# The low fp16 parts of the experts' gated products move from VectorE to GpSimd, and every down product runs as three fp16 passes

## What was changed

GpSimd gets a loop of its own that subtracts the high part from `hT` and writes the low part, for all 136 steps. ScalarE casts in every step, every down product is three fp16 passes, the parts have four buffers (`HR`) instead of two, `hT` is freed by the subtraction, and the multiply that scaled the fp32 down weights is gone.

```diff
-        hh = sb4("hh", [P, 2, CH], F16)
-        hl = sb4("hl", [P, 2, CH], F16)
+        hh = sb4("hh", [P, HR, CH], F16)
+        hl = sb4("hl", [P, HR, CH], F16)
...
-                ch(dve.tensor_scalar(wd_flat, wd_flat, w_scale[:, 2:3], None, ALU.mult))
...
             def _(pe):
-                    if whole(j):
-                        pe.wait_ge(h_done, j + 1)
-                        pe.matmul(ps_f[c % 2][:], wd[:, e, :], hT[:, j % HR, :], start=(e == 0), stop=(e == EP)) \
-                            .then_inc(down_done, 1)
-                    else:
-                        pe.wait_ge(low_done, splits(j) + 1)
-                        product(ps_f[c % 2][:], wd_h, e, hh[:, splits(j) % 2, :], hl[:, splits(j) % 2, :],
-                                start=(e == 0), stop=(e == EP)).then_inc(down_done, 1)
+                    pe.wait_ge(low_done, j + 1)
+                    product(ps_f[c % 2][:], wd_h, e, hh[:, j % HR, :], hl[:, j % HR, :],
+                            start=(e == 0), stop=(e == EP)).then_inc(down_done, 1)
...
             def _(act):
                 def high(j):
-                    if whole(j):
-                        return
-                    n = splits(j)
                     act.wait_ge(h_done, j + 1)
-                    if n >= 2:
-                        before = next(i for i in range(j - 1, -1, -1) if splits(i) == n - 2 and not whole(i))
-                        act.wait_ge(down_done, before + 1)
-                    act.copy(hh[:, n % 2, :], hT[:, j % HR, :]).then_inc(high_done, 1)
+                    if j >= HR:
+                        act.wait_ge(down_done, j - HR + 1)
+                    act.copy(hh[:, j % HR, :], hT[:, j % HR, :]).then_inc(high_done, 1)
...
+            @block.gpsimd
+            def _(pool):
+                for j in range(NJ):
+                    pool.wait_ge(high_done, j + 1)
+                    pool.tensor_tensor(hl[:, j % HR, :], hT[:, j % HR, :], hh[:, j % HR, :], ALU.subtract).then_inc(low_done, 1)
+
             @block.vector
             def _(dve):
-                def low(j):
-
-                    if whole(j):
-                        return
-                    n = splits(j)
-                    dve.wait_ge(high_done, n + 1)
-                    dve.tensor_tensor(hl[:, n % 2, :], hT[:, j % HR, :], hh[:, n % 2, :], ALU.subtract).then_inc(low_done, 1)
-
...
-                    if j:
-                        low(j - 1)
...
                     if j >= HR:
-                        dve.wait_ge(down_done, j - HR + 1)
+                        dve.wait_ge(low_done, j - HR + 1)
...
-                low(NJ - 1)
```

More of the change, by code:

```diff
@@ L1696, in experts @@
             LATE = 2
[L1698 to L1704, removed]
             @block.sync
```

## The computation

```python
# _L1_ffn_ref: 32 routed experts of width 64, a shared one of width 128
topk_idx, topk_w = _gate(x, gate_w, gate_bias)          # 8 of 32 experts a token
g = jnp.einsum('th,eih->eti', x, expert_gate)
u = jnp.einsum('th,eih->eti', x, expert_up)
outs = jnp.einsum('eti,ehi->eth', jax.nn.silu(g) * u, expert_down)
...
final = (gathered * topk_w[:, :, None]).sum(1)
shared = _mlp(residuals, shared_gate, shared_up, shared_down)
return final.reshape(orig_shape) + shared
```

## Baseline

| | before |
|---|---|
| time, median of 3 | 1962.47 us |
| profiled execution: time, span | 1962.59 us, 1960.8 us |
| PE busy | 1483.6 us, 76% |
| ACT busy | 1458.0 us, 74% |
| DVE busy | 805.8 us, 41% |
| POOL busy | 41.1 us, 2% |
| in 1760 to 1800 us: PE, DVE, ACT, POOL busy | 40.00, 36.00, 23.18, 0.00 us |

### Profiler output for the unedited kernel

How to read it: one execution, slowest core, us unless ns; L and a number is a source line. 1 busy time by engine, 2 the same in 40 slices (tenths; PEclk the granted TensorE clock), 3 DMA queues, 4 the chain that set the end, 5 groups by cost and what they waited for, 6 DMA issues and landing times. The chain is left out here.

```text
span 1960.8 us, 29063 instructions
## 1 busy us (share of the span) xinstructions
PE 1483.6 (76%) x9484; PEld 567.9 (29%) x9484; DVE 805.8 (41%) x1901; ACT 1458.0 (74%) x1943; POOL 41.1 (2%) x111
## 2 busy tenths in 40 slices
PE   2499999999996699999999963581526044999993
PEld 1322222222223222222222212361216042444441
DVE  5701111111117311111111126555748875999895
ACT  4599999999995699999999955353687232555554
POOL 2200000000002000000000000000000000000000
PEclk9899999999998899999999986695768556999997
DMA  2011111111100011111111110000000005755541
GB/s 60 24 28 31 28 32 31 28 31 27 32 19 20 25 32 28 28 34 27 32 27 29 31 60 17 11 1 15 1 0 0 0 0 86 154 119 125 127 89 43
DMA packets 128735, 75.28 MB, mean 38 GB/s; under 512 B 73520, under 2 KB 111152, under 8 KB 128304
## 3 DMA queue, kind: packets, MB, share of 16 engines
q1 hardware_dynamic: 128688, 74.74, 16.0%
HBM read 40.63 MB, written 2.62 MB: 22 GB/s over the span
## 5 line engine op out<-in xcount | busy, mean ns | idle before, releaser
L708 ACT ACTIVATE prob<-ps_s 128x1024 f32<-128x1024 f32 x1024 | 975.2, 1023 | 38.2 <-PE ps_s L636 27.9
L651 PE MATMUL ps_o<-prob,vts 128*32 128x512 f32 x4096 | 548.3, 607 | 0.2
L636 PE MATMUL ps_s<-qts,kts 64*128 64x512 bf16 x2048 | 401.2, 389 | 65.9 <-ACT prob L708 33.4
L636 PEld LDWEIGHTS ps_s<-qts,kts 64*128 64x128 bf16 x2048 | 97.7, 93 | 584.2 <-ACT prob L708 547.5
L731 DVE RECIPROCAL rec<-ps_t 128x8 f32<-128x8 f32 x64 | 13.3, 208 | 596.1 <-PE ps_t L669 596.1
L1795 ACT ACTIVATE silu<-p_g,g_scale 128x512 f32<-128x512 f32 x136 | 93.4, 686 | 109.8 <-PE p_g L1726 109.7
L723 DVE COPY stack<-ps_o 128x512 f32<-128x512 f32 x64 | 44.3, 692 | 293.2 <-PE ps_o L651 293.2
L651 PEld LDWEIGHTS ps_o<-prob,vts 128*32 128x32 f32 x4096 | 80.7, 108 | 119.3 <-issue 117.2
L1827 DVE TENSOR_TENSOR sw<-silu,wb 128x512 f32<-128x512 f32 x128 | 88.1, 688 | 42.7 <-ACT silu L1795 23.8
L669 PE MATMUL ps_t<-sel_sb,stack 128*128 128x34 f32 x512 | 103.8, 288 | 1.8 <-DVE stack L723 1.8
L1836 DVE SCALAR_TENSOR_TENSOR hT<-p_u,h_scale,sw 128x512 f32<-128x512 f32 x128 | 95.5, 746 | 0.9
(11 more groups left out here) (286 smaller groups left out, 1658.3 us busy)
## 6 DMA issues: line engine op xcount, KB each, us to landing
wb<-w_by_expert SPq DMA_DIRECT2D x64, 512.0 KB, 7.8
kts<-KTa SPq DMA_DIRECT2D x128, 128.0 KB, 2.0
qts<-QT SPq DMA_DIRECT2D x64, 128.0 KB, 2.0
vts<-V SPq DMA_DIRECT2D x128, 32.0 KB, 2.0
xs<-in_x SPq DMA_DIRECT2D x4, 512.0 KB, 6.0
xslot<-xn SPq DMA_DIRECT2D x32, 64.0 KB, 1.9
out<-xs SPq DMA_DIRECT2D x4, 512.0 KB, 3.2
wg<-in_wg SPq DMA_DIRECT2D x1, 1088.0 KB, 5.1
```

Of the source, the lines that this page charges most:

```text
L636: last = pe.matmul(ps_s[:, 2 * (x % 2) + i, :], kts[rows, kt * P:(kt + 1) * P], qts[rows, r, :], start=True, stop=True)
L651: mm = pe.matmul(ps_o[VW * j:VW * (j + 1), r, :], vts[:, kt, :], prob[:, 2 * slot + j // 2, 512 * i:512 * (i + 1)], start=(kp == 0), stop= ...
L708: act.activation(prob[:, x % RING, :], ps_s[:, 2 * (x % 2):2 * (x % 2) + 2, :].rearrange("p a n -> p (a n)"), ACT.Exp).then_inc(exp_done[x ...
```

## Forecast, written ahead of the run

TensorE at full clock was taken to bound the expert loop, VectorE close behind; afterwards a chain through GpSimd. 13 us more for 136 steps, less 1.35 for a removed multiply, gave 1973 us, range 1951 to 1990.

## Measured

About level: a run takes 0.38% more time than it did.

The changed kernel took 1968.36 us, the median of six runs (1963.42 to 1969.29), beside 1960.49 us before, also of six (1956.14 to 1962.85). The ratio is 1.0038, with a 95% interval of 1.002 to 1.0056: slower by 0.4%. The profiled execution has a span of 1967.3 us, 6.5 us more than before.

A forecast was written before the change was run, and what follows sets the result against it.

The forecast's parts named there:

- the loop's 13 us: Expert loop: a step of 2.09 us, 0.095 us more for each of 136 steps, makes the kernel 13 us slower.
- 2.98 + X: Expert loop: time of two steps, from silu, hand-overs, cast, three down passes and the GpSimd subtraction X.
- the step of 2.09 us: Expert loop: length of one step after the change, with the GpSimd subtraction taken as 1.2 us.
- X: Time of the GpSimd subtraction of one step, taken as 1.2 us from the pace of GpSimd's copies.
- The most that X may be: Expert loop: two steps stay under 3.88 us of TensorE passes only if the GpSimd subtraction takes at most 0.9 us.
- The chain itself: Expert loop: p_g products, silu, cast, GpSimd subtraction and three down passes go around in two steps, 2.98 us plus the subtraction.
- more buffers don't help: Expert loop: more buffers don't shorten the chain, since TensorE takes a down product two steps late as before.

## Afterwards

### Why the prediction came out right in size and not in cause

The prediction gave 1973 us and a slower kernel, because a subtraction on GpSimd would lengthen the loop by 13 us. (13 less 1.35 on 1962.47 us is 1974, so the 1973 is 1 us short of its own sum.) The kernel is slower, 1968.4 beside 1960.5 us, ratio 1.0038 (1.002 to 1.0056), but for another reason. That the time fell close is luck: the loop's 13 us did not come, and a cost of 5.6 us that the prediction didn't have came in their place.

**The main cause is a delay of 5.6 us on GpSimd in the attention, 1,500 us ahead of the change, which the subtraction brings about; most likely it is a load of code.** An all-reduce on GpSimd stands between the preparation of queries and keys and the attention proper, and everything waits for it. Before, it begins 0.1 us after its configuration instruction, at 86.6 us. After, it begins 5.6 us after, at 92.3. The subtraction seems to need other code than the all-reduce: it is brought in at 1645.5 us, where nobody waits, and the next execution has to bring the all-reduce's back where all wait. The kernel before with one column subtracted on GpSimd and nothing else took 1967.71 us beside 1963.45, ratio 1.0025; its all-reduce begins 6.0 us after the configuration, and its one subtraction 7.1 us after its own. The changed kernel with a small all-reduce added at the start, where the load is hidden, took 1962.37, ratio 0.9998. The Trainium skill, "GPSIMD Engine Reference", section "Instruction dispatch", states such a load on the first call to freshly loaded code, about 6 us with no instruction in the profile; the trace agrees, with 5.6 us after the configuration instruction. That code is what moves, no trace shows: in those 5.6 us no engine is busy and no transfer is recorded. The runs show that the delay comes with the subtraction and that an earlier all-reduce takes it away. The prediction had no term for it, and the page before could not show one, as there the all-reduce follows its configuration within 0.1 us.

**The step that failed is the sum of the chain, "2.98 + X", and with it the step of 2.09 us.** The prediction let each step wait on a chain that goes around once in two steps: products for p_g, silu, cast, subtraction, three down passes. X, the subtraction, was taken as 1.2 us and is 1.158. The rest was taken as 2.98 and is 2.83. The difference is the start of the cast, taken as 0.77 us after that of silu, which one step before the change has (1769.20 to 1769.97). There the cast was waiting for `hT` of VectorE (1769.19 and 0.75 long). One step earlier it starts 0.58 us after silu (1767.26 to 1767.84):

```profile
1767.26 0.69 ACT L1795 ACTIVATE silu<-p_g,g_scale 128x512 f32<-128x512 f32 x1 [0.96 <-PE p_g L1726]
...
1767.84 0.61 ACT L1777 CAST hh<-hT 128x512 f16<-128x512 f32 x1
...
1769.19 0.75 DVE L1836 SCALAR_TENSOR_TENSOR hT<-p_u,h_scale,sw 128x512 f32<-128x512 f32 x1
1769.20 0.69 ACT L1795 ACTIVATE silu<-p_g,g_scale 128x512 f32<-128x512 f32 x1 [0.26 <-PE p_g L1726]
...
1769.97 0.62 ACT L1777 CAST hh<-hT 128x512 f16<-128x512 f32 x1
```

After the change it is 0.58 us as well, 0.19 less than taken; the hand-overs and the passes are 0.04 more. So two steps take 3.99 us and not 4.18, a step 1.995 us, the same as before, and the loop is 0.5 us longer, not 13. The most that X may be for TensorE to run without waiting is 1.05 us by this, not 0.9; the measured 1.158 lies above both.

**The chain itself was right.** It does set the step: with GpSimd's subtraction drawn out by 0.14 us, as two instructions, the loop grew by 10.2 us, half of 0.14 for each of 136 steps within a us, though GpSimd is idle for 0.88 us ahead of each pair. It was also right that more buffers don't help as long as TensorE takes the down product two steps late. With three steps in place of two the chain has a step more to go around in and no longer sets the pace: TensorE runs its nine passes in 1.94 us, the loop is 9 us shorter, and the kernel took 1958.72 us, ratio 0.9982, with the load still exposed. With the load hidden as well it took 1954.23 us, ratio 0.9957 (0.9944 to 0.997).

**What each half of the change does.** Before, TensorE sets the step, three of nine passes and one of ten, with VectorE close behind, as the prediction had it. Three passes in every step with the subtraction left on VectorE took 1969.11 us, ratio 1.0035: `hT`, cast and subtraction, in turn on VectorE and ScalarE, then go around in 2.04 us a step. The subtraction on GpSimd with the fp32 products kept, and the load hidden, took 1968.35 us, ratio 1.0029. Each half alone loses, together they come out even, and the load tips the balance.

**The rest of the 6.5 us of the spans.** The exponentials of the attention start 5.8 us later (95.4 and 101.2). The multiply of 1.35 us that is gone, and 0.65 us of small differences in the layers between that were not followed up, leave 5.1 at the start of the loop. The loop adds 0.5, and 0.9 are added behind it, where the last two subtractions on GpSimd, 2.27 us in a row, have no other work to hide them. 5.1 + 0.5 + 0.9 is 6.5. These parts are of one execution each, and the start of the loop alone shifts by more than the small ones: 1652.6 us before, 1650.8 in the kernel before with nothing but the small all-reduce added.

### What to carry to other kernels

Before giving an engine that loads its code a new kind of operation, look where else in the program, and in the next execution, it will have to load the old one back: a small operation of the old kind, placed where the engine is idle, hid the 5.6 us here. An idle engine inside a chain that goes around in a fixed number of steps sets the pace all the same; one more step of distance between producer and consumer was worth 9 us here with the subtraction on GpSimd, and nothing with it on VectorE, where the way around did not pass through TensorE. And read a hand-over from several rows, or from one in which nothing else could have been waited for.

### What the runs showed of the hardware that was not expected

What the subtraction leaves behind on GpSimd seems to last from one execution to the next: the delay of 6.0 us (87.6 to 93.6) in the kernel with one subtracted column is in the attention, ahead of the subtraction of the same execution, and without any subtraction the all-reduce follows its configuration within 0.1 us (86.5 to 86.6).

VectorE and GpSimd, each subtracting 256 columns from two operands in SBUF, take turns for the most part: 0.42 and 0.91 us where VectorE was first, 0.67 and 0.89 where GpSimd was. The Trainium skill, "SBUF — State Buffer", section "Who interferes with whom", states that a VectorE instruction with two SBUF inputs contends with a GpSimd instruction that reads SBUF, that the pair of ports they share is an exclusive lock, and that the order of issue decides who blocks; this trace agrees, the one behind being drawn out by 0.24 and 0.47 us. In the changed kernel itself the two hardly meet: `sw`, which reads two such operands, has a median of 693 ns there, and 1147 ns at most.

VectorE's operations follow one another faster than their durations say: with the subtraction on VectorE in every step, the subtraction lasts 0.69 us and the next operation starts 0.61 us after it did, and the three of a step, 2.12 us together, went round in 2.04, a wait of 0.07 for the cast included.

One GpSimd instruction of 512 columns takes 1.16 us, two of 256 take 1.30, so, as an estimate from these two, about 0.14 us of each do not depend on the columns.
